# Two attention layers: DMA bit copies feed float32r transposes, and the first layer also stores the residual plus the next output bias

### What is the reference?

```python
h = relu(layernorm(x)); x = x + L1(h, adj)
h = relu(layernorm(x)); x = x + L2(h, adj)
# L1: scores = q @ k.T / sqrt(32) + beta * adj, -9e15 where adj <= 0
#     out = softmax(scores) @ v
# L2: a = q @ k.T * 384 ** -0.5 + adj; a row that is all zero gives zeros
#     out = (softmax(a) @ v) @ Wo.T + bo
```

### What was edited?

In both attention layers, SyncE copies the probabilities of a head (128 x 512 words) and the normalised rows h (128 x 768 words) from SBUF to SBUF into float32r tiles, bit for bit, and TensorE turns these with a float32r identity. ScalarE may overwrite a probability tile once its copy has landed. L1 stores a second result, its output plus L2's output bias, and L2 loads that as residual in place of its own addition. In L2 three halvings of the score rows are made for a unit and five for a whole graph. The lists of all engines and the order of PSUM fills are rearranged to suit; in L1 the copies of turned blocks out of PSUM go from 6 on ScalarE and 6 on VectorE to 4 and 8 for a graph, in L2 they stay 6 and 6.

```diff
+            def store_biased(b):
+                sp.wait_ge(biased_made, b + 1)
+                sp.dma_start(rows(biased_dst, b), handover.biased_sb[:]).then_inc(handover.biased_stored, 16)
+            def move_probs(u, n):
+                if not live(u):
+                    return
+                sp.wait_ge(exp_made, heads_per * u + 2 * n + 2)
+                wait(sp, probs_moved[n], 16 * u)
+                if live(u - 2):
+                    wait_filled(sp, "t", u - 2, n)
+                sp.dma_start(probs_r[u % 2][:, n].bitcast(F32), probs[u % 2][:, n]).then_inc(probs_moved[n], 16)
+            def move_h(b):
+                if not 0 < b < graphs:
+                    return
+                sp.wait_ge(h_ready, 2 * b + 2)
+                wait_filled(sp, "ht", b - 1, 1)
+                sp.dma_start(h_r[:].bitcast(F32), h_sb[:]).then_inc(h_moved, 16)
...
+            for u in range(units + after):
+                b, g = u // CT, u % CT
+                if g == 0:
+                    if masked and 0 < b - 1 < graphs:
+                        store(b - 2)
+                        load_res(b - 1)
+                        store_biased(b - 2)
...
+                move_probs(u, 3)
+                if masked and g == 1:
+                    move_h(b + 2)
+                for n in range(PER_TILE - 1):
+                    move_probs(u + 1, n)
...
+            def add_next_bias(b):
+                pool.wait_ge(out_made, b + 1)
+                wait(pool, handover.biased_stored, 16 * b)
+                pool.tensor_tensor(handover.biased_sb[:], out_sb[:], next_bias_sb[:].unsqueeze(1).to_broadcast([P, RT, D]),
+                                   ALU.add).then_inc(biased_made, 1)
...
@@ exponentials (ScalarE)
-                if live(u - 2):
-                    wait_filled(act, "t", u - 2, n)
+                wait(act, probs_moved[n], 16 * (u - 1))
...
@@ transpose_h (TensorE)
+                            if b == 0:
+                                done = nc.tensor.transpose(bank[:, at:at + P], h_sb[:, t, block_at], ident[:])
+                            else:
+                                done = nc.tensor.transpose(bank[:, at:at + P].bitcast(F32R), h_r[:, t, block_at],
+                                                           ident_r[:])
...
@@ transpose_probs (TensorE)
-                pe.wait_ge(exp_made, heads_per * u + 2 * n + 2)
+                pe.wait_ge(probs_moved[n], 16 * (u + 1))
...
-                        done = nc.tensor.transpose(bank[:, at:at + P], probs[u % 2][:, n, t, k * P:(k + 1) * P],
-                                                   ident[:])
+                        done = nc.tensor.transpose(bank[:, at:at + P].bitcast(F32R),
+                                                   probs_r[u % 2][:, n, t, k * P:(k + 1) * P], ident_r[:])
```

More of the change, by code:

```diff
@@ L46 @@
 LARGE = 3.0e38
+UNIT_FOLDS, GRAPH_FOLDS = 3, 5
 def wait(eng, sem, value):
@@ L143, in __init__ @@
         self.out_sb = sb("out", [P, RT, D])
+        self.biased_sb = sb("biased", [P, RT, D])
         self.first_loaded = nc.alloc_semaphore("first_loaded")
+        self.biased_stored = nc.alloc_semaphore("biased_stored")
         self.stored = [nc.alloc_semaphore(f"stored{n}") for n in range(len(sources))]
-        ctx.callback(lambda: release(nc, [self.first_loaded, *self.stored]))
+        ctx.callback(lambda: release(nc, [self.first_loaded, self.biased_stored, *self.stored]))
     def load_first(self, sp, layer):
@@ L707, in _, with mha_layer @@
             for_graphs(pe, graphs, graph, peeled=3)
-def mha_layer(nc, tag, graphs, src, adj, weights, handover, layer, qk_bias, v_bias, beta, out_bias, scale, dst):
+def mha_layer(nc, tag, graphs, src, adj, weights, handover, layer, qk_bias, v_bias, beta, next_bias, scale,
+              residual, dst, biased_dst):
     masked = beta is not None
@@ L735, in mha_layer @@
         ident = sb("ident", [P, P])
+        ident_r = sb("ident_r", [P, P], F32R)
         w_hi = sb("w_hi", [P, mats, CT, D], F32R)
@@ L752, in mha_layer @@
         probs = [sb(f"probs{n}", [P, PER_TILE, RT, NODES]) for n in range(2)]
+        h_r = sb("h_r", [P, RT, D], F32R)
+        probs_r = [sb(f"probs_r{n}", [P, PER_TILE, RT, NODES], F32R) for n in range(2)]
         probs_t = [sb(f"probs_t{n}", [P, PER_TILE, RT, NODES]) for n in range(2)]
@@ L766, in mha_layer @@
         if masked:
+            next_bias_sb = sb("next_bias", [P, D])
             att = sb("att", [P, RT, D])
         else:
-            fold = [sb(f"fold{n}", [P, PER_TILE * RT, NODES >> (n + 1)]) for n in range(7)]
-            neg_sum = [sb(f"neg_sum{n}", [P, HEADS, RT, 1]) for n in range(2)]
+            fold = [sb(f"fold{n}", [P, PER_TILE * RT, NODES >> (n + 1)]) for n in range(UNIT_FOLDS - 1)]
+            part = sb("part", [P, HEADS * RT, NODES >> UNIT_FOLDS])
+            part_fold = [sb(f"part_fold{n}", [P, HEADS * RT, NODES >> (UNIT_FOLDS + n + 1)])
+                         for n in range(GRAPH_FOLDS - 1)]
+            neg_sum = sb("neg_sum", [P, HEADS, RT, 1])
             sum_empty = sb("sum_empty", [P, HEADS, RT])
@@ L804, in mha_layer @@
         exp_made = sem("exp_made")
+        h_moved = sem("h_moved")
+        probs_moved = [sem(f"probs_moved{n}") for n in range(PER_TILE)]
         inv_made = sem("inv_made")
         out_made = sem("out_made")
+        if masked:
+            biased_made = sem("biased_made")
         if not masked:
@@ L811, in mha_layer, with folded @@
             sums_inverted = sem("sums_inverted")
-            res_bias_made = sem("res_bias_made")
             at_hi_made = sem("at_hi_made")
             inv_spread = sem("inv_spread")
-        folds = 8
-        vectors = 1 + (2 + 1 if masked else 0) + (0 if masked else 1)
+        vectors = 1 + (2 + 1 + 1 if masked else 0)
         heads_per = 2 * PER_TILE
         after = 2 if masked else 4
+        def folded(u):
+            return UNIT_FOLDS * (u + 1) + GRAPH_FOLDS * (u // CT)
         def live(u):
@@ L835, in bank_fills @@
                     if g == 0:
-                        order += [("t", u - 1, 0), ("ht", b + 1, 0), ("ht", b + 1, 1), ("o", u - 2), ("t", u - 1, 1),
-                                  ("q", u + 2), ("t", u - 1, 2), ("t", u - 1, 3), ("k", u + 2)]
+                        order += [("ht", b + 1, 0), ("ht", b + 1, 1), ("o", u - 2), ("t", u - 1, 0), ("q", u + 2),
+                                  ("t", u - 1, 1), ("t", u - 1, 2), ("k", u + 2), ("t", u - 1, 3)]
                     elif g == 1:
-                        order += [("q", u + 2), ("t", u - 1, 0), ("o", u - 2), ("t", u - 1, 1), ("v", b + 1, 0),
-                                  ("t", u - 1, 2), ("t", u - 1, 3), ("turn", b - 1, 0), ("k", u + 2),
+                        order += [("t", u - 1, 0), ("q", u + 2), ("t", u - 1, 1), ("o", u - 2), ("t", u - 1, 2),
+                                  ("t", u - 1, 3), ("k", u + 2), ("turn", b - 1, 0), ("v", b + 1, 0),
@@ L892, in load_res @@
             def load_res(b):
-                wait(sp, out_made if masked else res_bias_made, b)
-                sp.dma_start(res_sb[:], rows(src, b)).then_inc(res_loaded, 16)
+                if masked:
+                    wait(sp, out_made, b)
+                else:
+                    if b == 0:
+                        sp.wait_ge(handover.biased_stored, 16 * graphs)
+                    for t in range(RT if b > 0 else 0):
+                        wait_stored(sp, "y", b - 1, t)
+                sp.dma_start(res_sb[:], rows(residual, b)).then_inc(res_loaded, 16)
             def store(b):
@@ L916, in _ @@
             load_res(0)
+            move_h(1)
+            for n in range(PER_TILE - 1):
+                move_probs(0, n)
+            load_x(2)
             sp.wait_ge(w_split, mats)
             weights.load(sp, layer + 1)
[L919 to L936, removed]
+            for u in range(units + after):
[5 more added lines that the diff above has]
+                        store_biased(b - 2)
+                elif g == 1:
+                    if not masked and 0 < b - 1 < graphs:
+                        load_res(b - 1)
+                        store(b - 2)
+                    if b + 2 < graphs:
+                        load_adj(b + 2)
+                if not masked and g == 2:
+                    move_h(b + 2)
+                if g == 2 and b + 3 < graphs:
+                    load_x(b + 3)
+                move_probs(u, 3)
+                if masked and g == 1:
+                    move_h(b + 2)
+                for n in range(PER_TILE - 1):
+                    move_probs(u + 1, n)
+                if u == units - 2:
+                    wait_filled(sp, "ht", graphs - 1, 1)
+                    sp.wait_ge(sbias_made, graphs)
+                    handover.load_first(sp, layer + 1)
             store(graphs - 1)
+            if masked:
+                store_biased(graphs - 1)
             if layer + 1 == len(handover.sources):
@@ L974, in fold_scores, with fold_parts @@
```

(224 more changed lines are left out.)

69 lines of the change are left out of this document (11 added, 58 removed).

### Where does the old version spend its time?

The page is one execution under the profiler, slowest core; times in us unless marked ns, Lnnn a source line. Parts: engine busy times, 40 slices in busy tenths (PEclk is TensorE's granted clock), DMA queues, the critical chain, the costliest instruction groups (busy, mean ns, idle before and its releaser), DMA issues. The chain is left out here.

```text
span 3231.6 us, 73779 instructions
## 1 busy us (share of the span) xinstructions
PE 3113.5 (96%) x24768; PEld 2869.6 (89%) x24768; DVE 2362.2 (73%) x7985; ACT 2026.7 (63%) x5841; POOL 2057.2 (64%) x2591
## 2 busy tenths in 40 slices
PE   7999997999999999799999999979999997999998
PEld 7999997888888887688888888869999997999998
DVE  6888886777777776577777777757777775777776
ACT  3444443988988988788888888854444443333332
POOL 4777776332323332688888888866777775666666
PEclk9999998999999999899999999989999998999999
DMA  3232222221212121212111111112222211222222
GB/s 117 93 97 90 90 90 73 82 71 57 74 55 73 55 73 49 87 55 60 59 60 55 55 55 58 53 56 78 66 66 70 74 62 62 95 95 94 91 90 79
DMA packets 175173, 235.83 MB, mean 73 GB/s; under 512 B 10704, under 2 KB 174800, under 8 KB 174800
## 3 DMA queue, kind: packets, MB, share of 16 engines
q1 hardware_dynamic: 174800, 231.12, 22.9%
HBM read 168.17 MB, written 62.91 MB: 72 GB/s over the span
## 5 line engine op out<-in xcount | busy, mean ns | idle before, releaser
L1095 ACT ACTIVATE l_probs<-l_neg_scores,l_neg_max 128x256 f32<-128x256 f32 x1536 | 767.2, 505 | 32.2 <-PE l_m_ps L1473 17.5
L1269 DVE CUSTOM_DVE_ANT_0 l_neg_scores<-l_s_ps,l_sbias 128x256 f32<-128x256 f32 x1536 | 562.0, 419 | 212.2 <-PE l_s_ps L1461 212.2
L1473 PE MATMUL l_m_ps<-l_ident,l_probs 128*128 128x128 f32 x3072 | 432.1, 275 | 1.1 <-ACT l_probs_t L1105 0.8
L1473 PEld LDWEIGHTS l_m_ps<-l_ident,l_probs 128*128 128x128 f32 x3072 | 347.8, 140 | 61.3 <-ACT l_probs L1095 32.3
L980 POOL TENSOR_TENSOR l_fold<-l_fold 128x512 f32<-128x512 f32 (+2 forms) x576 | 314.8, 547 | 45.2
L1279 DVE COPY l_probs_t<-l_m_ps 128x512 f32<-128x512 f32 x384 | 254.5, 684 | 67.1 <-PE l_m_ps L1473 67.0
L1095 ACT ACTIVATION_READ_ACCUMULATOR l_probs<-l_neg_scores,l_neg_max 128x1 f32 x1536 | 297.7, 194 | 0.0
L980 POOL TENSOR_TENSOR l_fold<-l_neg_scores 128x1024 f32<-128x1024 f32 x96 | 227.5, 2370 | 71.7 <-DVE l_neg_max L1269 71.3
L1105 ACT COPY l_probs_t<-l_m_ps 128x512 f32<-128x512 f32 x384 | 224.4, 585 | 43.3 <-PE l_m_ps L1473 42.5
L1437 PE MATMUL l_m_ps<-l_ht_hi,l_w_hi 128*128 128x256 f32 x1152 | 226.1, 305 | 2.8 <-DVE l_ht_lo L1245 2.8
L1461 PE MATMUL l_s_ps<-l_qk 32*128 32x256 f32 x3072 | 221.0, 402 | 4.6 <-DVE l_neg_max L1269 4.6
(11 more groups left out here) (270 smaller groups left out, 9088.0 us busy)
## 6 DMA issues: line engine op xcount, KB each, us to landing
graph_adj<-in_adj SPq DMA_DIRECT2D x160, 256.0 KB, 4.0
x<-graph_out SPq DMA_DIRECT2D x96, 384.0 KB, 2.8
graph_x<-x SPq DMA_DIRECT2D x96, 384.0 KB, 3.4
l_res<-x SPq DMA_DIRECT2D x64, 384.0 KB, 3.6
graph_x<-in_x SPq DMA_DIRECT2D x32, 384.0 KB, 4.6
l_res<-in_x SPq DMA_DIRECT2D x32, 384.0 KB, 3.9
h<-graph_out SPq DMA_DIRECT2D x32, 384.0 KB, 2.8
graph_h<-h SPq DMA_DIRECT2D x32, 384.0 KB, 4.3
```

The source lines that it names most:

```text
L1095: nc.scalar.activation(probs[u % 2][:, n, t], neg_scores[u % 2][:, n, t], ACT.Exp, bias=neg_max[b % 2][:, head, t:t + 1], scale=-1.0, accu ...
L1269: nc.vector.tensor_tensor_reduce(neg_scores[u % 2][:, n, t], s_ps[n][:, t], sbias[b % 2][:, t], -scale, LARGE, ALU.add, ALU.min, neg_max[b ...
L1473: done = nc.tensor.transpose(bank[:, at:at + P], probs[u % 2][:, n, t, k * P:(k + 1) * P], ident[:])
```

### What were the times without the change?

| what | value |
|---|---|
| median of three runs | 3231.86 us |
| profiled execution | 3233.47 us |
| span of its trace | 3231.6 us |
| TensorE (PE) busy | 3113.5 us, 96% |
| VectorE (DVE) busy | 2362.2 us, 73% |
| GpSimd (POOL) busy | 2057.2 us, 64% |
| ScalarE (ACT) busy | 2026.7 us, 63% |
| DMA moved | 235.83 MB, mean 73 GB/s |

### What happened to the run time?

New time over old: 0.9783, so faster.

| | before | after |
|---|---|---|
| median | 3232.24 us (4 runs) | 3161.81 us (4 runs) |
| ratio after / before, 95% interval | | 0.9783 [0.9766, 0.98] |
| span of the profiled execution | 3231.6 us | 3158.4 us |
| TensorE busy | 3113.5 us | 3036.0 us |
| ScalarE busy | 2026.7 us | 1985.8 us |

What follows compares the result with a forecast made beforehand. The prediction took TensorE to bound both attention layers. Cheaper turned blocks, 3444 in all, would save 120 to 155 us, less 30 us given back, for 3125 us, range 3075 to 3200 (faster 0.8).

Steps and rivals of the forecast that it cites:

- TensorE binds: Both attention layers: TensorE sets the time, busy 627.75 of 630 us in L1 and 669.92 of 690 in L2.
- all of a block's saving lies on the path: Turned blocks on TensorE, both layers: the whole 120 to 155 us saved on 3444 blocks shortens the kernel.
- the biased store and the halvings lie off it: L1's second stored result and L2's score-row halvings: claimed off the path; the store adds 384 KB to a graph in L1.
- the price of a block: TensorE's turned blocks: 0.055 to 0.065 us each in float32r against 0.099 in float32, saving 0.035 to 0.045 us each.
- Given back: Both attention layers: 30 us taken off the saving for engines waiting on each other and a DMA close to full.
- a nearly full DMA: L1: traffic rises from about 1.4 to 5.2 MB a graph, taking 17 us of about 17.8 at about 305 GB/s.
- TensorE and ScalarE waiting on each other: L1: TensorE work falls to about 560 us while ScalarE still has about 526, so the two wait for each other more.
- The forecast's way to slower: Copies in both layers at half rate: DMA sets 29 and 28 us a graph, kernel about 3730 us; slower had chance 0.15.

### Why was the prediction right in direction and range, and wrong in its terms?

**Main cause.** TensorE sets the pace of both attention layers, and one turned block of 128 x 128 fell from 0.099 to 0.079 us between starts. A graph has 54 of them and became 1.2 us shorter in each layer, and the kernel 70.4 us faster (3232.24 to 3161.81 us; forecast were 3125 us and a range of 3075 to 3200). With all copies, the new order and the moved additions kept and only the blocks turned as float32 again, the kernel took 3232.91 us, 0.9995 of before. As an estimate from the mean spacings in the traces, 3072 blocks of probabilities at 0.021 us and 372 of the rows h at about 0.03 save some 75 us; less about 6 us for the waits on copies this is close to what was measured.

**What held.** That TensorE binds, that all of a block's saving lies on the path, and that the biased store and the halvings lie off it: TensorE was busy for all of 550 us in L1 and 700 us in L2, before and after.

**The step that failed: the price of a block.** It was extended from float32r products of 256 and 384 columns (0.120 and 0.177 us) down to 128 columns as 0.055 to 0.065 us, a saving of 0.035 to 0.045 us and of 120 to 155 us in all. That straight line does not reach down to 128 columns. A plain float32r product of 128 columns took 0.105 us between starts, hardly less than the 0.120 of 256 columns, and the kernel with it for the probabilities took 3234.61 us: no gain at all. In the transpose mode it is 0.079 us, a saving of 0.020. In a kernel that loaded only 96 of a block's 128 columns and still streamed 128, it was 0.066 us (one run, 3128.58 us), so the streaming alone does not set the price: the width of the loaded block counts, or that of the rows written to PSUM, which shrank with it. Why float32r is cheaper than float32 in the transpose mode stays open: the mean record of a load is 140 ns before and 141 after. A narrower streamed operand was not tried.

The Trainium skill, "TensorE: Matmul & The Clock Gate", section "Back-to-back issue gap", gives about 81 ns for each product at 128 columns in a sustained stream of pairs of a load and a product. The traces here agree in part: 79 ns for float32r in the transpose mode, but 99 ns for float32 in that mode and 105 ns for plain float32r products. The Trainium skill, "Perfetto Trace Analysis", section "Transposes", advises the transpose operation over a standard product. Here that choice is 0.079 against 0.105 us for each block in float32r, and the whole gain.

**Given back: 30 us forecast, about 6 measured.** The forecast took off 30 us for a nearly full DMA and for TensorE and ScalarE waiting on each other. With ScalarE writing the float32r tiles itself and no copies of the probabilities, the kernel took 3155.62 us, and a graph of L1 still took about 21.65 us. These copies cost one wait of 4.5 us at the start of L1, while that layer's pipeline fills, and little more; ScalarE, busy for 494 of 550 us, held TensorE up nowhere in that stretch. That the total came out as close as it did is luck: the saving was put too high and the loss too high as well.

**A reading that was wrong.** The stages were cut at 560, 1190 and 1880 us. In the trace before, L1 runs from 552 to 1308 us and L2 on to 2177, so a graph of L1 took 22.8 us and not 20, and came down to 21.7 and not 17.8; a graph of L2 took 26.05 us and not 21.5. The forecast of a DMA close to full came from that error: 5.2 MB in 21.7 us are 240 GB/s, and the measured 250 GB/s are a share of 0.74.

**The forecast's way to slower** had the copies at half rate, so that the DMA sets 29 and 28 us for a graph of the two layers, and the kernel takes 3730 us. From the true times of a graph before, 22.8 and 26.05 us, the same 29 and 28 would give about 3490 us, by estimate. It did not happen: with the copies the DMA moved no less for its share than before, 250 GB/s at 0.74 against 65 GB/s at 0.22.

### What carries over to other kernels?

Price a small TensorE operation by an operation of the same width, mode and load pattern: here a line through products of 256 and 384 columns gave about 0.06 us for 128, and the price was 0.079 in the transpose mode and 0.105 without it. Turn such blocks with the transpose mode and in float32r together, as neither float32 with the mode (0.099 us) nor float32r without it (0.105 us) gave the gain. Find the borders of a layer by its first instruction and its long wait before dividing a window by a count.

### What did the runs show of the hardware that was not expected?

- At 128 columns the spacing of TensorE, in the stretches of eight blocks shown, was 0.099 us for float32 transposes, 0.079 for float32r transposes and 0.105 for plain float32r products, all with a fresh stationary block; the mean load took 140, 141 and 191 ns.
- 32 fewer stationary columns, and with them 32 fewer rows written, took 13 ns from the spacing (0.079 to 0.066 us) and 16 ns from the mean load (141 to 125 ns).
- SyncE's queue carried 768 SBUF-to-SBUF copies of 256 KB beside all other traffic, 250 GB/s in L1, with a median of 2.8 us from issue to landing, and the pace of TensorE in the steady part was the same without them (about 21.65 us for a graph of L1 either way).
